# A fused transformer kernel: the second attention's row maxima put into the queries by VectorE's transpose and DMA instead of TensorE and an addition, and each key tile weighed in one piece

## The diff under test

The four turning matmuls and VectorE's addition go. GpSimd puts the high and low parts of the maxima side by side, VectorE transposes them within 32 x 32 blocks, SyncE stores the result to DRAM and reads it back by two DMAs into the two spare rows of each head in the query tiles themselves, from which the second scores are now made. SyncE's spreads for the next batch are dealt out over the blocks, 24 of them at a time, around these placements. The reductions lead by 8 pairs instead of 6. All units weigh in one piece after four `E` and two `M`. GpSimd normalizes after it has split the maxima, not before.

```diff
-LEAD = 6
+LEAD = 8
+def spread_some(engine, tiles, batch, first, last):
+    for n in range(first, last):
+        g, rest = divmod(n, 2 * PARTS_OF * HG)
+        part, rest = divmod(rest, 2 * HG)
+        kind, j = divmod(rest, HG)
+        to = (tiles.k, tiles.q)[kind][batch % 2]
+        src = ((tiles.high, tiles.low)[part % 2], (tiles.high, tiles.low)[part // 2])[kind]
+        row, at = 64 * kind + 16 * g + KPH * j, 32 * j + KPH * part
+        engine.dma_start(to[at:at + KPH, g, :].bitcast(F32),
+                         src[row:row + KPH, :].bitcast(F32)).then_inc(tiles.spread[g], 16)
...
-        for kind in "EMEEMEW" if first and u == 2 else "EMEwEMEw":
+        for kind in "EMEEMEW":
...
-        if u == 6 and number + 1 < BLOCKS_ALL:
-            items.append(("C", None, None))
...
-                def columns(number, o):
-                    pe.wait_ge(cols_done, number + 1)
-                    for t in range(4):
-                        last = nc.tensor.matmul(o[:, t * TILE:(t + 1) * TILE],
-                                                max_cols[:, t, :, :].rearrange("p j c -> p (j c)"),
-                                                identr[:, :], start=True, stop=True)
-                    last.then_inc(ring_full, 1)
...
                     if u == 0 and head == HEADS[0]:
-                        pe.wait_ge(q_ready, number + 1)
+                        pe.wait_ge(max_in, 32 * (number + 1))
                     rows = slice(32 * head, 32 * head + 32)
-                    nc.tensor.matmul(o, k[batch % 2][rows, n % GROUPS, u * TILE:(u + 1) * TILE], q_max[rows, number % 2, :],
+                    at = n // GROUPS * BANK
+                    nc.tensor.matmul(o, k[batch % 2][rows, n % GROUPS, u * TILE:(u + 1) * TILE],
+                                     q[batch % 2][rows, n % GROUPS, at:at + BANK],
...
-                def add_columns(number, bank, full):
-                    batch, n = divmod(number, BLOCKS_OF)
-                    at = n // GROUPS * BANK
-                    dve.wait_ge(ring_full, full)
-                    nc.vector.tensor_tensor(q_max[:, number % 2, :], q[batch % 2][:, n % GROUPS, at:at + BANK].bitcast(F32),
-                                            ring[:, bank, :], ALU.add).then_inc(q_ready, 1)
+                def turn_maxima(number):
+                    dve.wait_ge(cols_done, number + 1)
+                    if number:
+                        dve.wait_ge(max_stored, 16 * number)
+                    nc.vector.transpose(max_rows[:, :], max_cols[:, :, :, :].rearrange("p a j t -> p (a j t)")
+                                        .bitcast(F32)).then_inc(max_turned, 1)
...
                             if which == PAIRS - LEAD and number + 1 < BLOCKS_ALL:
                                 row_maxima(number + 1)
-                        elif kind == "C":
-                            add_columns(number + 1, at % 3, at + 1)
-                        at += kind in IN_RING
+                            if which == PAIRS - LEAD + 2 and number + 1 < BLOCKS_ALL:
+                                turn_maxima(number + 1)
...
-                for g in range(1, GROUPS):
-                    spread_group(sp, tiles, 0, g, (0,), spread[g])
+                def place_maxima(number):
+                    batch, n = divmod(number, BLOCKS_OF)
+                    h, g = divmod(n, GROUPS)
+                    sp.wait_ge(max_turned, number + 1)
+                    sp.dma_start(max_dram.rearrange("c (b q) -> b c q", q=32), max_rows[:, :]).then_inc(max_stored, 16)
+                    sp.wait_ge(max_stored, 16 * (number + 1))
+                    stored = max_dram.rearrange("(a j t) q -> a j (t q)", a=2, j=HG)
+                    for part in range(2):
+                        at = MAX_ROWS + part
+                        sp.dma_start(q[batch % 2][at:at + 32 * (HG - 1) + 1:32, g, h * BANK:(h + 1) * BANK].bitcast(F32),
+                                     stored[part]).then_inc(max_in, 16)
+                spread_group(sp, tiles, 0, 1, (0,), spread[1])
+                spread_group(sp, tiles, 0, 2, (0,), spread[2])
+                place_maxima(0)
+                spread_group(sp, tiles, 0, 3, (0,), spread[3])
                 for g in range(GROUPS):
                     sp.dma_start(k[1][:, g, :].bitcast(F32), tiles.k_init[:, :].bitcast(F32)).then_inc(odd_set, 16)
                     sp.dma_start(q[1][:, g, :].bitcast(F32), xT[:, PAD + N:PAD + N + S]).then_inc(odd_set, 16)
                 sp.wait_ge(odd_set, 16 * 2 * GROUPS)
-                for batch in range(1, B):
-                    sp.wait_ge(split_done, 2 * batch + 2)
-                    for g in range(GROUPS):
-                        spread_group(sp, tiles, batch, g, (0, 1), spread[g])
...
+                for number in range(BLOCKS_ALL - 1):
+                    batch, n = divmod(number, BLOCKS_OF)
+                    spreads = batch + 1 < B
+                    begun = 24 * (n - 3) + 8
+                    if spreads and n >= 3:
+                        spread_some(sp, tiles, batch + 1, begun, begun + 16)
+                    place_maxima(number + 1)
+                    if spreads and n == 2:
+                        sp.wait_ge(split_done, 2 * batch + 4)
+                    if spreads and n >= 2:
+                        spread_some(sp, tiles, batch + 1, begun + 16, begun + 24)
...
                     if n % GROUPS == 0 and number:
                         bring_divisors(number // GROUPS - 1)
-                        normalize(number // GROUPS - 1)
                     if number + 1 < BLOCKS_ALL:
                         largest(number + 1)
+                    if n % GROUPS == 0 and number:
+                        normalize(number // GROUPS - 1)
```

More of the change, by code:

```diff
@@ L392 @@
 SPREADS = 16 * PARTS_OF * HG
+SPREAD_DMAS = 2 * PARTS_OF * HG * GROUPS
 class SecondTiles:
@@ L618, in second_attention_order @@
     n = number % BLOCKS_OF
-    first = n % GROUPS == 0
-    last = first and number > 0
+    last = n % GROUPS == 0 and number > 0
     for u in range(UNITS):
         half = 0
-        for kind in "EMEEMEW" if first and u == 2 else "EMEwEMEw":
+        for kind in "EMEEMEW":
             if kind == "E":
@@ L727, with second_attention_stage @@
 EARLY = TILES - 4
-def second_attention_stage(core, xT, tiles, ident, bias_out, mla, router, logits, weights, iota, gate, gate_dram,
-                           x_first, loads, sums, divisors, inverse, ao):
+def second_attention_stage(core, xT, tiles, bias_out, mla, router, logits, weights, iota, gate, gate_dram,
+                           x_first, loads, sums, divisors, inverse, ao, ident, max_dram):
     nc = core.nc
@@ L752, in second_attention_stage @@
         pairs = core.ps("m_pairs", [D, 2, 2, BANK], st)
-        q_max = core.sb("m_q_max", [D, 2, BANK], F32R, st)
         half_max = core.sb("m_half_max", [D, 2, 2 * PAIRS], F32, st)
-        row_max = core.sb("m_row_max", [D, 4, HG], F32, st)
-        max_cols = core.sb("m_max_cols", [D, 4, HG, 32], F32R, st)
-        identr = core.sb("m_ident", [D, D], F32R, st)
+        row_max = core.sb("m_row_max", [D, HG, 4], F32, st)
+        max_cols = core.sb("m_max_cols", [D, 2, HG, 4], F32R, st)
+        max_rows = core.sb("m_max_rows", [D, 32], F32, st)
         probs = core.sb("m_probs", [D, SLOTS, HG, BANK], F32, st)
@@ L767, in second_attention_stage @@
         pair_taken = core.sem("m_pair_taken")
-        q_ready = core.sem("m_q_ready")
+        max_turned = core.sem("m_max_turned")
+        max_stored = core.sem("m_max_stored")
+        max_in = core.sem("m_max_in")
         high_done = core.sem("m_high_done")
@@ L778, in second_attention_stage @@
         ao_done = core.sem("m_ao_done")
-        turn = core.sem("m_turn")
         piece_in = core.sem("m_piece_in")
@@ L803, in second_attention_stage @@
         ORDER = [second_attention_order(number) for number in range(BLOCKS_ALL)]
-        IN_RING = "EPCOR"
-        KINDS = ["C"]
+        IN_RING = "EPOR"
+        KINDS = []
         START = []
@@ L816, in second_attention_stage @@
                     KINDS.append(kind)
-        BY_VECTOR = [sum(kind == "C" for kind in KINDS[:at + 1]) for at in range(len(KINDS))]
         def by_scalar(at):
-            return at + 1 - BY_VECTOR[at]
+            return at + 1
         with nc.Block() as block:
@@ L829, in bank @@
                     if at >= 3:
[L830 to L833, removed]
+                        pe.wait_ge(ring_taken, by_scalar(at - 3))
                     return ring[:, at % 3, :]
@@ L848, in largest @@
                     for m in range(2):
-                        rows = slice(64 * jp + 32 * m, 64 * jp + 32 * m + 32)
+                        rows = slice(64 * jp + 32 * m, 64 * jp + 32 * m + MAX_ROWS)
                         last = nc.tensor.matmul(pairs[:, pair % 2, m, :], q[batch % 2][rows, g, at:at + TILE],
@@ L883, in weigh @@
                                                 start=(g == 0 and u == 0),
```

(56 more changed lines are left out.)

## The program it belongs to

```python
Q = (hs @ q_w + q_b).reshape(B, S, H, HD).transpose(0, 2, 1, 3)
K = (hs @ k_w + k_b).reshape(B, S, H, KPH).transpose(0, 2, 1, 3)
V = (hs @ v_w + v_b).reshape(B, S, H, KPH).transpose(0, 2, 1, 3)
scores = jnp.einsum('bhsk,bhtk->bhst', Q[..., :KPH], K) / math.sqrt(KPH)
attn = jax.nn.softmax(scores, axis=-1)
ao = jnp.einsum('bhst,bhtv->bhsv', attn, V)
```

## Where the time went without the edit

| | us |
|---|---|
| median of 3 runs | 1675.53 |
| lowest, highest | 1675.08, 1686.8 |
| profiled execution, its span | 1676.9 |
| busy in the span: PE, DVE, ACT, POOL | 1526.8, 1304.4, 1297.8, 506.0 |
| first and last start of the addition L1047 (32 of them) | 529.1, 1130.5 |
| mean granted TensorE clock | 0.957 |

### Profiler output for the unedited kernel

One profiled execution on the slowest core, in us unless ns is written; L12 is line 12 of the kernel. 1 busy time (PEld: TensorE's weight loads), 2 busy tenths in 40 slices (PEclk: granted clock), 3 DMA queues, 4 the chain that ended last, 5 costly groups with the idle time before them and its releaser, 6 DMA issues. The chain is left out here.

```text
span 1676.9 us, 38699 instructions
## 1 busy us (share of the span) xinstructions
PE 1526.8 (91%) x13966; PEld 829.5 (49%) x13966; DVE 1304.4 (78%) x1900; ACT 1297.8 (77%) x2494; POOL 506.0 (30%) x736
## 2 busy tenths in 40 slices
PE   8999999999997999999999999999999995683397
PEld 5555555555553344443434344445677751233386
DVE  5777777777759999999999999985755446985475
ACT  5777777777762999889988999998788868974287
POOL 1222222222236100101010101213789841223466
PEclk9999999999995999999999999999999997996699
DMA  2121123232203111001001100102335400003221
GB/s 85 22 94 56 56 75 129 75 129 75 88 19 99 47 31 20 5 14 31 12 5 22 31 19 15 30 1 78 70 68 94 93 25 0 1 0 144 64 64 33
DMA packets 49677, 84.77 MB, mean 51 GB/s; under 512 B 19264, under 2 KB 25032, under 8 KB 49168
## 3 DMA queue, kind: packets, MB, share of 16 engines
q1 hardware_dynamic: 44176, 76.19, 17.2%
q0 software_dynamic: 5376, 6.96, 1.5%
HBM read 32.72 MB, written 23.92 MB: 34 GB/s over the span
## 5 line engine op out<-in xcount | busy, mean ns | idle before, releaser
L953 ACT ACTIVATE m_probs<-m_ring 128x512 f32<-128x512 f32 x1024 | 542.7, 597 | 76.8 <-PE m_ring L867 61.2
L1033 DVE TENSOR_REDUCE m_half_max<-m_pairs 128x2 f32<-128x1024 f32 x512 | 587.6, 1212 | 11.3 <-PE m_pairs L850 10.8
L328 DVE TENSOR_REDUCE a_neg_max<-a_scores 128x1 f32<-128x1024 f32 x257 | 310.4, 1214 | 91.1 <-PE a_scores L242 91.1
L316 ACT ACTIVATE a_probs<-a_scores,a_neg_max 128x1024 f32<-128x1024 f32 x256 | 285.1, 1114 | 122.4 <-DVE a_neg_max L328 122.4
L882 PE MATMUL m_acc<-m_probs,m_v_aug 128*32 128x256 f32 (+1 forms) x4032 | 326.0, 396 | 0.0
L867 PE MATMUL m_ring<-m_q_max,m_k 32*128 32x512 f32 x1024 | 317.8, 497 | 4.1 <-DVE m_q_max L1047 3.0
L850 PE MATMUL m_pairs<-m_k,m_q 32*128 32x512 f32 x1024 | 263.7, 512 | 13.5 <-DVE m_half_max L1033 9.5
L242 PE MATMUL a_scores<-a_q,a_k_own 64*128 64x512 f32 x516 | 258.4, 617 | 6.0 <-ACT a_probs L316 5.6
L242 PE MATMUL a_scores<-a_q,a_k_other 64*128 64x512 f32 x516 | 256.8, 617 | 1.3 <-ACT a_probs L316 0.8
L867 PEld LDWEIGHTS m_ring<-m_q_max,m_k 32*128 32x128 f32 x1024 | 146.6, 183 | 216.7 <-ACT m_probs L953 110.9
L374 POOL TENSOR_TENSOR a_scaled<-values,a_inv 128x128 f32<-128x128 f32 x256 | 102.1, 399 | 371.9 <-DVE a_inv L355 240.9
(11 more groups left out here) (313 smaller groups left out, 2087.0 us busy)
## 6 DMA issues: line engine op xcount, KB each, us to landing
sorted_tokens<-a_blank SPq DMA_DIRECT2D x8, 2176.0 KB, 7.3
e_gates<-sorted_results SPq DMA_DIRECT2D x64, 256.0 KB, 9.1
a_k_other<-a_k_own SPq DMA_DIRECT2D x66, 128.0 KB, 2.3
m_k<-m_k_init SPq DMA_DIRECT2D x8, 512.0 KB, 3.8
m_q<-xT SPq DMA_DIRECT2D x8, 512.0 KB, 4.2
f_records<-sorted_tokens SPq DMA_DIRECT2D x40, 68.0 KB, 1.9
e_w<-e_w_dram SPq DMA_DIRECT2D x1, 2064.0 KB
xT<-x_t_dram SPq DMA_DIRECT2D x4, 512.0 KB, 5.9
```

What stands on the lines that cost most here:

```text
L316: nc.scalar.activation(probs[:, g, :], scores[:, slot(h * G + g), :], ACT.Exp, bias=neg_max[:, g:g + 1], accum_out=total[:, g:g + 1]).then ...
L328: nc.vector.tensor_reduce(neg_max[:, i % G:i % G + 1], scores[:, slot(i), :], AX, ALU.max, negate=True).then_inc(max_done, 1)
L953: nc.scalar.activation(probs[:, u % SLOTS, head, :], ring[:, bank, :], ACT.Exp, scale=0.5).then_inc(ring_taken, 1)
L1033: nc.vector.tensor_reduce(half_max[:, pair // PAIRS % 2, at:at + 2], pairs[:, pair % 2, :, :], AX, ALU.max).then_inc(pair_taken, 1)
```

## Measured

New time over old: 1.241, so slower.

| | before | after |
|---|---|---|
| median, us | 1678.91 (4 runs) | 2083.33 (4 runs) |
| profiled execution's span, us | 1676.9 | 2067.6 |
| mean granted TensorE clock | 0.957 | 0.75 |
| first to last score of the second attention, us | 529.8 to 1152.0 | 533.4 to 1541.7 |

The kernel became slower by 24%: the ratio to before is 1.241, with a 95% interval of 1.2371 to 1.2449. Of the 390.7 us between the two spans, 386.1 lie between the first and the last score of the second attention, which now takes 1008.3 us instead of 622.2.

The account below looks back on a forecast made before the run. VectorE was taken as the bound where the change acts. The sum was 1675.5 - 16 (addition replaced) + 2 (longer end without reductions) + 3 (DMA chain) + 10 (block 1) = 1674.5 us; predicted no change, 1674 us, range 1660 to 1692.

Parts of the forecast that it names:

- it isn't the bound, so that buys little by itself: TensorE where the change acts: it loses four turning matmuls and two half pieces for one; little gain, no term in the sum.
- The transpose: VectorE, each block: a small transpose estimated at 0.15 us replaces the 0.67 us addition of L1047.
- The chain of two DMAs: Maxima cross two DMAs, about 5 us against five reductions, 5.75 us: almost hidden, 3 us put on the whole.
- The term of 10 us for block 1: Block 0: placement for block 1 waits behind eight 512 KB loads; maxima near 562 us instead of 551, 10 us once.
- VectorE's saving: VectorE, second attention: 0.5 us less in each of 32 blocks, 16 us.
- The way to the slower side that was named: SyncE's chain late in every block by 1 us beyond the five reductions, 31 blocks: 1705 us; slower by over 1%: 0.25.

## Afterwards

### Why the prediction was wrong

The prediction was no change, 1674 us within 1660 to 1692. The kernel took 2083.33 us.

**The main cause.** Weighing each key tile in one piece put four scores in a row ahead of it, on a ring of three banks. TensorE then waits 0.25 to 0.30 us for ScalarE in every unit, and ScalarE and VectorE wait while it weighs. With that, the clock that TensorE is granted in the second attention sank from 0.99 to 0.56, that is to 1.2 GHz for most of the stage, and TensorE became the bound: a unit took 2.61 us at full clock and 4.06 us at half, where before VectorE's two reductions of 1.15 us set 2.3 us. With the half pieces put back between the scores, and all else of the change kept, the kernel took 1672.02 us, against 1677.51 before. The clock fell this far only together with a second edit, the matmuls for the maxima over 16 rows of each head instead of 32: with 32 rows and the single piece, the clock of the stage was 0.89 and the kernel took 1809.71 us.

**How much is the wait, how much the clock.** An estimate from two stage windows. The changed kernel had 1008.3 us at a mean of 0.56, so 121 us at full and 887 at half clock. The same kernel with the maxima's matmuls over 32 rows had 750.5 us at 0.89, so 585 and 165. Both do 256 units; solved for the two rates, that gives 2.70 us for a unit at full clock and 4.20 at half, all extras included. At full clock throughout the stage would take 691 us, 69 more than the 622.2 of before; the other 317 us are the clock's (that the shorter exponentials below bring back as much is chance). With 32 rows the clock's part is only 59 us (750.5 - 691). The timeline's 2.61 and 4.06 us for plain units agree.

**The step that failed.** The prediction said of TensorE that it lost the turning matmuls and got one piece for two halves, "but it isn't the bound, so that buys little by itself". It counted TensorE's work, which did become less, and not the order, whose cost the sum put at nothing; VectorE stayed the bound in it. From the trace of before it could be worked out:

```profile
710.94 12.96 ACT L953 ACTIVATE m_probs<-m_ring 128x512 f32<-128x512 f32 x24
...
712.02 0.64 PE L882 MATMUL m_acc<-m_probs,m_v_aug 128*32 128x256 f32 x8
...
712.59 0.49 PE L867 MATMUL m_ring<-m_q_max,m_k 32*128 32x512 f32 x1
```

ScalarE took 12.96 us for 24 exponentials, 0.54 each; there are three banks; and the next score starts 0.57 us after a half weighing does, so a whole one is 2 x 0.57 us in which no score comes. In the old order that time was cut in two, with two scores ahead of each half, and TensorE was never idle before a score for want of a bank (2.9 us of idle time in 400, none of it ScalarE's). In the new one the unit is the sum of a part bound by the ring and a part in which ScalarE starves. Two half pieces placed back to back at the unit's end lost as much as the single one (2087.4 us), so it is the place and not the width; exponentials over half of the queries, which free the banks sooner, brought 317 of the 404 us back (1766.18 us), though the work of TensorE was the same.

**The step that was not made.** The prediction had no word on the clock, nor on the 16 rows over which the maxima's matmuls now run instead of 32. In time they are the same: 0.50 us each at full clock in the trace with either. But with 32 rows put back into the changed kernel it took 1809.71 us instead of 2083.33, with 1.00 of the clock between 600 and 700 us instead of 0.59. In the kernel before, the 16 rows alone took 1693.77 us (one run) against a median of 1677.51 and a slowest run of 1685.93, so at most 8 to 16 us can be put down to them. The order alone cost 141 us (1818.55, one run). Together they cost far more than the two apart: 404 us.

**What held.** Of the other terms, the two on the work of VectorE and SyncE were about right. The transpose took 0.20 us (0.15 was said) in place of an addition of 0.67. The chain of two DMAs was hidden: with the half pieces back, TensorE's matmuls waited for it 4.2 us in the whole stage, 1.6 before the first block, 2.2 before block 1 and 0.4 in all the rest, where 3 were put down. The term of 10 us for block 1 was too large. Its maxima arrived when forecast: in that run its first score starts at 561.60 us, where "near 562" was said, behind the eight large loads; but at half clock TensorE came late itself and waited only the 2.2 us. The forecast sum, 1674.5 us, stands beside 1672.02 measured with the halves back, and that is in part luck: that run has the 16 rows in it, which the sum left out, and in its trace the stage took 625.3 us at a clock of 0.95, no less than the 622.2 at 0.99 of before, so VectorE's saving did not shorten the stage there. The way to the slower side that was named, DMAs that come late in each block (1705 us), isn't what happened.

**How the clock behaved.** In the changed kernel it was 0.50 or 1.00 in most windows of 10 us of the stage and swung between the two: 1.00 from 570 to 590 us, 0.50 from 600 to 680, 1.00 from 690 to 700, 0.50 from 710 to 930, with pauses of 0.25 to 0.30 us for a bank in each unit. The Trainium skill's page "TensorE: Matmul & The Clock Gate", section "A second HAM failure mode: psum-queue depth-cycling", tells of a kernel whose cycling through PSUM banks lets the engine pause so often between groups of matmuls that its clock swings between the two levels. This case's traces agree in part: the clock swung with the pauses in, but mostly stayed at the lower level (0.56 in the mean), and it also swung with the shorter exponentials, where the pauses were gone (0.87).

**When it rose.** Between 560 and 1500 us the clock of the changed kernel rose six times, at about 568, 681, 937, 1066, 1101 and 1463 us. Each time TensorE had begun, 1 to 4 us earlier, two projection matmuls over all 128 rows and 512 columns, for example:

```profile
678.80 2.08 PE L896 MATMUL m_ring<-m_ao,w_out 128*128 128x512 f32 x2
...
680.00:690.00 10.00, 8.94 (x57) 2.93 (x55) 7.66 (x7) 7.47 (x15) 0.29 (x1) 0.93 0.11 21
```

The same holds for all five rises with both half pieces at the end of the unit and for all three with the shorter exponentials, if the last 5 us of the stage are left aside. It is not enough: in the changed kernel five other such pairs (at 798, 804, 838, 1193 and 1327 us) began at half clock and brought nothing. No run changed these matmuls, so that they cause the rise is not shown, only that it came with them.

**What stays open.** It is not settled why the rows in use matter to the clock, nor what held it at 0.50 from 800 to 840 us in the run with short exponentials, in which TensorE hardly paused (39.6 of 40 us busy). That run shortened ScalarE's work along with the wait, and no run took the wait away by a fourth bank, so the pause itself as the cause of the low clock is argued and not isolated. All kernels but the two compared at the start and the one with the halves back ran once.

### What to carry to other kernels

When work is merged into one larger piece on the engine that feeds the others, go through the order and not the sum: count the results that come in a row against the banks of the ring, and the time in which none comes against what the consumers still hold. Look at the granted clock of the stage first when a result is far off; what a change of order costs at full clock (an estimated 69 us here) can be the smaller part, and the clock that goes with it the larger: an estimated 317 us with 16 rows in use, 59 with 32. A matmul over fewer rows was no shorter here (0.50 us with 16 or 32), so cutting rows brought nothing by itself and, with the new order, cost clock.

### What the runs showed of the hardware

- With the same order and the same waits, the matmuls of the maxima over 16 instead of 32 rows took the granted clock of the stage from 0.89 to 0.56, and the kernel from 1809.71 to 2083.33 us. Each such matmul lasts 0.50 us at full clock in both. (One run with 32 rows.)
- TensorE was busy 94% of the time and kept half clock for over 200 us: in the changed kernel the clock was 0.50 in each 10 us from 710 to 930 us, with pauses of 0.25 us in 4.06. With the shorter exponentials it was busy 99% from 790 to 830 us, at 0.50 too.
- In three kernels with 16 rows and no weighing between the scores, all 14 rises of the clock within the second attention (its last 5 us left aside) came 1 to 4 us after a pair of matmuls over 128 rows and 512 columns had begun; in the changed kernel five more such pairs at half clock brought none.
- A transpose of 128 x 32 by VectorE took 0.20 us; a store to DRAM was issued at 655.30 us, and the loads that waited for it to land were issued at 657.28.
